# The low parts of the first FFN's down weights made on GpSimd instead of VectorE, with new step orders for four engines

### What does this kernel compute?

```python
def body(acc, ew):                       # one of 8 experts of ffn0
    e, wu, wd = ew                       # wu 256x128, wd 128x256
    w_t = jnp.sum(jnp.where(sel == e, top_scores, 0.0), axis=-1)
    xe = xf * w_t[:, None]
    h = jnp.square(jax.nn.relu(xe @ wu.T))
    return (acc + h @ wd.T, None)
```

### What does the change do?

GpSimd gets a fourth list of steps, `split_lo` of ffn0 for its down chunks; VectorE keeps the up chunks. The one semaphore `lo_done` of a layer becomes two, one for up and one for down. In attention, four semaphores that ordered VectorE's own instructions give way to the stream's `link` semaphore, with as many waits. All four tables of `TURNS` are rewritten, over their whole length; only the first row of three of them is shown.

```diff
 TURNS = {
     "vector": (
-        "004003333333330333303121000200021000331000201001111111111011010011100010010001100000000001101111111111111111"
+        "004033033003300023131002100001001101210011101211101101011100000011000100000000010111011111111111111110000001"
...
     "scalar": (
-        "002222020220200000100000130300031011131101111111011131010000013133111111000000000000000000100111011111110111"
+        "020220002200022010000012000031013111031111111010111100130000111111110000000000000030000100111101111110111111"
...
     "gpsimd": (
-        "001000212110000021221111100200002020022121211221111010100011100010000201020011100101001111111111000001111100"
+        "030333130333001110000012111110000000022011111102111221022002201122210100000200220100110010010111111111110000"
...
@@ ffn_pe
-            pe.wait_ge(f.lo_done, 2 * (j // f.nb) + 1)
+            pe.wait_ge(f.up_lo_done, j // f.nb + 1)
...
-            pe.wait_ge(f.lo_done, 2 * (j // f.nb) + 2)
+            pe.wait_ge(f.down_lo_done, j // f.nb + 1)
@@ attn_dve
-            v.tensor_tensor(w.top[:, :, here], w.top[:, :, here], nulls, ALU.max).then_inc(s.top_ready, 1)
-            dve.wait_ge(s.top_ready, half + 1)
+            link(v.tensor_tensor(w.top[:, :, here], w.top[:, :, here], nulls, ALU.max))
...
@@ split_lo
-        def split_lo(eng, v, f):
+        def split_lo(eng, v, f, which):
             for _, n, _, (raw, hi, lo) in chunks(f):
+                if n % 2 not in which:
+                    continue
                 yield
                 eng.wait_ge(f.hi_done, n + 1)
...
-                v.tensor_tensor(lo[:, halves[1], :], raw[:, halves[1], :], hi[:, halves[1], :].bitcast(fp32), ALU.subtract).then_inc(f.lo_done, 1)
+                v.tensor_tensor(lo[:, halves[1], :], raw[:, halves[1], :], hi[:, halves[1], :].bitcast(fp32),
+                                ALU.subtract).then_inc(f.down_lo_done if n % 2 else f.up_lo_done, 1)
@@ block.vector
-                    + [prepare(), split_lo(dve, v, f0), constants()])
+                    + [prepare(), split_lo(dve, v, f0, (0,)), constants()])
@@ block.gpsimd
-                    + [split_lo(pool, nc.gpsimd, f1)])
+                    + [split_lo(pool, nc.gpsimd, f1, (0, 1)), split_lo(pool, nc.gpsimd, f0, (1,))])
```

More of the change, by code:

```diff
@@ L90 @@
     "vector": (
-        "004003333333330333303121000200021000331000201001111111111011010011100010010001100000000001101111111111111111"
-        "100000010011100000010001000100101110011101110101100001101001000110000111101001000111000110101111001001100100"
-        "110001110001100000010101101011101110011111110011101111110001100010000110001000100101001001111010010110111101"
-        "111111111"),
+        "004033033003300023131002100001001101210011101211101101011100000011000100000000010111011111111111111110000001"
@@ L95 @@
+        "001110001000100000010010111010101111010110001100100101100010011101000101010001101001111100100111001010011100"
+        "010010000001010110110110011111110111110011101111000110001000010101001010100010101111011010111011101110110110"
+        "1"),
     "scalar": (
-        "002222020220200000100000130300031011131101111111011131010000013133111111000000000000000000100111011111110111"
-        "111101101001000010000000100001101110111011111010111000010000010000100001010011010001100101101111011100110000"
@@ L98 @@
-        "111111111111110111100000000000000000000010010111111111110111111111101010000100000001000000101010001001110011"
-        "10010111101111111111111111"),
+        "020220002200022010000012000031013111031111111010111100130000111111110000000000000030000100111101111110111111"
+        "101013100010300100100000001001011110111011013110101100100000010100010101000010011000010110011110100111001010"
+        "111111111111110111100000000000000001000010100111101111111011111111011010000100000100010001100100010010111111"
@@ L100 @@
+        "10111011111101011011101101"),
     "gpsimd": (
-        "001000212110000021221111100200002020022121211221111010100011100010000201020011100101001111111111000001111100"
-        "1000000001010111111111"),
+        "030333130333001110000012111110000000022011111102111221022002201122210100000200220100110010010111111111110000"
+        "011111001000000111010111011011"),
     "tensor": (
-        "000000000000120000000000001001000001000101110111111111111011111111111111101000010000000010010011100001010011"
@@ L105 @@
[L105 to L109, removed]
+        "000000000000000012000100000100000100111001110111011111111010111111111111101000010000000010001110010000111010"
@@ new lines @@
+        "010100100101010001110111000111001111011101111011010101100100100001010000010000000000010010010011111011011111"
+        "011101110111110101100110010000000000100001100000100101000100100010110011100101010000001001001011111110110111"
+        "110111111000011111100111101001111111100101000001000110100010011010101010110111010111101011001110011111011101"
+        "101010010100010100000000000100010010000010010000111001000110111111001101101111101110111101001111111011011011"
+        "10011101110111101"),
@@ L469 @@
 ATTN_SEMS = ("proj_psum proj_copied rotary_step qkv_ready hi_staged lo_staged slots_clear stage_ready null_prod null_score "
-             "kq_psum kq_copied s1_full s1_read top_ready slot_step slots_ready max_psum q2_ready s2_full s2_biased p_raw "
-             "from_pool pv_done o_copied ob_psum null_in for_pool fin_step rows_biased att_ready aT_psum aT_ready out_psum")
+             "kq_psum kq_copied s1_full s1_read slots_ready max_psum q2_ready s2_full s2_biased p_raw "
+             "from_pool pv_done o_copied ob_psum null_in for_pool rows_biased att_ready aT_psum aT_ready out_psum")
 HALF_HEADS = H // 2
@@ L755, in attn_pool, with attn_dve @@
             v.tensor_tensor(at[:, T:HC], at[:, T:HC], f.bias_k(h, P), ALU.add).then_inc(s.from_pool, 1)
-def attn_dve(nc, dve, s, g, f, n, b):
+def attn_dve(nc, dve, s, g, f, link, n, b):
     w, v = s.attn, nc.vector
@@ L778, in place_maxima @@
             nulls = w.null_s[:, :].rearrange("p (t h) -> p t h", h=H)[:, :, here]
-            v.tensor_tensor(w.top[:, :, here], w.top[:, :, here], nulls, ALU.max).then_inc(s.top_ready, 1)
-            dve.wait_ge(s.top_ready, half + 1)
-        v.tensor_scalar(at[:, :, :, KQ:KQ + 1], top, -1.0, None, ALU.mult).then_inc(s.slot_step, 1)
-        dve.wait_ge(s.slot_step, 2 * b + half + 1)
+            link(v.tensor_tensor(w.top[:, :, here], w.top[:, :, here], nulls, ALU.max))
+        link(v.tensor_scalar(at[:, :, :, KQ:KQ + 1], top, -1.0, None, ALU.mult))
         v.scalar_tensor_tensor(out=at[:, :, :, KQ + 1:KQ + 2], in0=top, scalar=-1.0, in1=at[:, :, :, KQ:KQ + 1].bitcast(fp32),
@@ L826, in attn_dve @@
         yield
-        dve.wait_ge(s.top_ready, 2)
         v.tensor_tensor(w.null_d[:, :], w.null_s[:, :], w.top[:, :, :].rearrange("p t h -> p (t h)"), ALU.subtract).then_inc(s.null_in, 1)
@@ L845, in attn_dve @@
         v.tensor_tensor(w.num[:, :, :, :], num, w.nulls[:, :, :, :], ALU.add)
-        v.tensor_tensor(w.den[:, :, :], den, w.null_p[:, :].rearrange("p (t h) -> p t h", h=H), ALU.add).then_inc(s.fin_step, 1)
-        dve.wait_ge(s.fin_step, 1)
+        link(v.tensor_tensor(w.den[:, :, :], den, w.null_p[:, :].rearrange("p (t h) -> p t h", h=H), ALU.add))
         num, den = w.num[:, :, :, :], w.den[:, :, :]
-    v.reciprocal(w.rden[:, :, :], den).then_inc(s.fin_step, 1)
-    dve.wait_ge(s.fin_step, 2 if f.null else 3)
+    link(v.reciprocal(w.rden[:, :, :], den))
     v.tensor_tensor(heads(w.att[:, :, :]), num, w.rden[:, :, :].unsqueeze(3).broadcast_to([P, ST, H, HD]), ALU.mult).then_inc(s.att_ready, 1)
@@ L909, in ffn_layer @@
             return group(layer=layer, nb=nb, nj=E * nb // 2, other_nj=E * other_nb // 2, up=up, up_hi=up[1], up_lo=up[2],
-                         down=down, down_hi=down[1], down_lo=down[2], hi_done=sem(f"{name}_hi"), lo_done=sem(f"{name}_lo"),
+                         down=down, down_hi=down[1], down_lo=down[2], hi_done=sem(f"{name}_hi"), up_lo_done=sem(f"{name}_up_lo"), down_lo_done=sem(f"{name}_down_lo"),
                          loaded=[sem(f"load_{name}_{n}") for n in range(2 * E * nb // (2 * nb))], chunk=2 * nb, **own)
@@ L1122, in _ @@
             in_turn("vector", [of_stream(s, dve, lambda s, f, n, c: ffn_dve(nc, dve, s, g, f, links[s.number], n, c),
-                               lambda s, f, n, b: attn_dve(nc, dve, s, g, f, n, b), before) for s in streams]
-                    + [prepare(), split_lo(dve, v, f0), constants()])
+                               lambda s, f, n, b: attn_dve(nc, dve, s, g, f, links[s.number], n, b), before) for s in streams]
+                    + [prepare(), split_lo(dve, v, f0, (0,)), constants()])
         @block.scalar
```

### Where does the old version spend its time?

How to read it: one execution, slowest core, us unless ns; L and a number is a source line. 1 busy time by engine, 2 the same in 40 slices (tenths; PEclk the granted TensorE clock), 3 DMA queues, 4 the chain that set the end, 5 groups by cost and what they waited for, 6 DMA issues and landing times.

```text
span 297.8 us, 5928 instructions; the slowest of 8 cores (295.5 to 297.8 us)
## 1 busy us (share of the span) xinstructions
PE 262.1 (88%) x1992; PEld 225.5 (76%) x1992; DVE 216.9 (73%) x776; ACT 195.3 (66%) x397; POOL 146.4 (49%) x189
## 2 busy tenths in 40 slices
PE   2399698878899879989999999978989599999995
PEld 1399588557566669789999999937556388999995
DVE  3799776589734467788878778967986549888672
ACT  2586798675574459588758768418658637689572
POOL 2033087831899406043657996333314406556752
PEclk9999779675555599999999999977556759999998
DMA  7889980000000000000599960000000000000000
GB/s 150 192 168 196 339 142 15 1 1 2 0 3 0 0 2 1 2 0 1 85 136 137 136 77 3 0 0 2 2 0 2 1 0 2 1 2 1 2 19 20
DMA packets 15711, 13.75 MB, mean 46 GB/s; under 512 B 1904, under 2 KB 13632, under 8 KB 15680
## 3 DMA queue, kind: packets, MB, share of 16 engines
q1 hardware_dynamic: 15680, 13.36, 25.6%
HBM read 12.04 MB, written 1.31 MB: 45 GB/s over the span
## 4 chain that ended last, share of the span: by engine, by line
PE 64%; DVE 10%; ACT 6%; SPq 6%; issue 4%; POOL 4%; DMA 4%; DVEq 0%; ACTq 0%; POOLq 0%
PE s_banks L232 7%; PE s_banks L262 6%; PE s_banks L534 6%; PE s_banks L234 6%; PE s_banks L233 6%; PE s_banks L256 6%; PE s_banks L257 6%; DMA ffn_down_raw<-in_down 4%; PE s_banks L590 3%; PE s_banks L541 3%; DVE s_junk L765 2%; PE s_banks L242 2%; SPq L1010 2%; PE s_banks L552 2%; PE s_banks L562 2%
## 5 line engine op out<-in xcount | busy, mean ns | idle before, releaser
L363 POOL TENSOR_TENSOR s_h_lo<-s_h,s_h_hi 128x512 fp32r<-128x512 f32 x56 | 75.5, 1357 | 79.5 <-ACT s_h L345 76.1
L340 ACT ACTIVATE s_h_hi<-s_scaled 128x512 fp32r<-128x512 f32 x96 | 59.7, 630 | 20.4 <-DVE s_scaled L391 12.7
L391 DVE SCALAR_TENSOR_TENSOR s_scaled<-s_banks,b,s_wb 128x256 f32<-128x256 f32 x128 | 54.1, 476 | 11.9 <-PE s_banks L234 11.1
L232 PE MATMUL s_banks<-s_x_hi,ffn_up_hi 128*128 128x256 f32 x192 | 58.6, 305 | 4.7 <-DVE ffn_up_lo L1025 4.1
L233 PE MATMUL s_banks<-s_x_lo,ffn_up_hi 128*128 128x256 f32 x192 | 56.0, 292 | 0.0
L234 PE MATMUL s_banks<-s_x_hi,ffn_up_lo 128*128 128x256 f32 x192 | 56.0, 291 | 0.0
L256 PE MATMUL s_banks<-s_h_hi,ffn_down_hi 128*128 128x256 f32 x192 | 50.6, 287 | 0.0
L257 PE MATMUL s_banks<-s_h_hi,ffn_down_lo 128*128 128x256 f32 x192 | 49.4, 281 | 0.0
L345 ACT ACTIVATE s_h<-s_scaled 128x512 f32<-128x512 f32 x76 | 47.2, 622 | 0.0
L232 PEld LDWEIGHTS s_banks<-s_x_hi,ffn_up_hi 128*128 128x128 f32 x192 | 38.6, 201 | 6.8 <-issue 4.9
L262 PE MATMUL s_banks<-s_h_lo,ffn_down_hi 128*128 128x256 f32 x192 | 39.0, 286 | 3.0 <-DVE s_h_lo L401 2.9
(11 more groups left out here) (162 smaller groups left out, 518.3 us busy)
## 6 DMA issues: line engine op xcount, KB each, us to landing
ffn_up_raw<-in_up SPq DMA_DIRECT2D x4, 512.0 KB, 12.0
ffn_down_raw<-in_down SPq DMA_DIRECT2D x4, 512.0 KB, 12.3
table_k<-curves_dram SPq DMA_DIRECT2D x16, 128.0 KB, 6.9
table_q<-curves_dram SPq DMA_DIRECT2D x16, 128.0 KB, 9.8
ffn_up_raw<-in_up SPq DMA_DIRECT2D x4, 256.0 KB, 7.2
ffn_down_raw<-in_down SPq DMA_DIRECT2D x4, 256.0 KB, 8.2
curves_dram<-s_curves SPq DMA_DIRECT2D x4, 256.0 KB, 14.5
wqkv<-in_wqkv SPq DMA_DIRECT2D x2, 192.0 KB, 3.5
```

The lines of the kernel that those rows point to most:

```text
L232: mm(u, f.up_hi[:, k, :], m.x_hi[:, :], start=True, stop=False)
L340: nc.scalar.activation(m.h_hi[:, j % NH, :], m.scaled[:, j % NS, :], rounded).then_inc(s.hi_full, 1)
L363: nc.gpsimd.tensor_tensor(m.h_lo[:, j % NH, :], m.h[:, j % NH, :], m.h_hi[:, j % NH, :].bitcast(fp32), ALU.subtract).then_inc(s.lo_pool, 1)
L391: i = v.scalar_tensor_tensor(out=m.scaled[:, j % NS, k * T:(k + 1) * T], in0=s.ps[:, j % NU, k * T:(k + 1) * T], scalar=f.b1[:, 2 * j + k: ...
```

### How fast was the old version?

| what | before |
|---|---|
| time, median of 3 runs | 299.01 us (299.0 to 300.08) |
| span of the profiled execution, slowest core | 297.8 us |
| spans of the 8 cores | 295.5 to 297.8 us |
| TensorE matmul busy (share of the span) | 262.1 us (88%) |
| VectorE busy | 216.9 us (73%) |
| ScalarE busy | 195.3 us (66%) |
| GpSimd busy | 146.4 us (49%) |
| chain of work that ended last: TensorE, VectorE, DMA | 64%, 10%, 4% |
| of that chain, the DMA ffn_down_raw<-in_down | 4% |

### What did the forecast say?

The prediction took VectorE and TensorE as full from 16 to 24 us, with TensorE slack from 24 to 32 us. It summed 299.0 - 1.5 (VectorE) - 1.0 (ScalarE) = 296.5 us, range 292.5 to 300.6 us.

### What happened to the run time?

Slower: a run takes 10.2% more time than it did.

The kernel after takes 329.72 us (median of 4 runs, 328.66 to 330.3) against 299.0 us before: a ratio of 1.102, with a 95% interval of 1.099 to 1.106. It is 30.7 us slower. The spans of its eight cores are 318.1 to 328.4 us.

The account below looks back on a forecast made before the run.

Parts of the forecast that it names:

- The rest of the tables: Rest of the rewritten tables: 270 us of work changed, no instruction added or dropped; counted as 0, with a wide error.
- VectorE gives up 3.3 us: First 30 us: eight down low parts, 3.3 us, leave VectorE; half counted, from 24 to 32 us, some 1.5 us gained.
- A little added: First 30 us: eight halves on GpSimd take 5 to 6 us, with a little added where VectorE works beside it.
- ScalarE's wait for the second FFN's down weights: ScalarE's order: first turns for these weights move from places 25 and 27 to 28 and 32; 1 of 1.8 us gained.
- The strongest way to the other side: Later stages: late input to one stream's step holds up the other; five waits of 0.6 us each give 301 us.

### Why was the prediction wrong?

The prediction was 296.5 us with a range of 292.5 to 300.6 us, and a chance of 0.21 for slower by over 0.5%. Measured were 329.7 us. The main cause: the rewritten step orders place VectorE's SBUF-to-SBUF instructions behind the start of GpSimd's subtractions, and most of those that meet one last until it has ended. With the new orders alone, and all the work on its old engines, the kernel took 332.0 us (median of two runs), with VectorE busy 29.4 us longer for the same instructions. With GpSimd's subtractions replaced by fills of nearly the same length, which read nothing, the distance between new and old orders fell from 30.7 to 8.1 us. So some 22 us hang on GpSimd's reads; part of them came by way of TensorE, which idled more and stood at its lower clock for 6.8, 8.6 and 3.4 us of three stages, against 0.8, 1.7 and 0 before.

Step by step:

- *The rest of the tables reorders 270 us of work with no instruction added or dropped; it was put at 0.* This is the step that failed. The same instructions took longer because of what ran beside them. A cast of 80 columns in the gate went from 201 to 708 ns, a multiplication of 16 columns from 176 to 780 ns, the low part of an activation from 816 to 996 ns, while the scaling that reads PSUM stayed at 476 ns. Many of the small ones form the chain by which the gate works out the experts' weights, in which each waits for the one before, and the stage's scaling for the last: 16.3 us were lost by the end of the second ffn0 stage and 26.3 by the end of the first ffn1 stage. The trace of before held the sign: the activation's low part stood at a mean of 816 ns, where it takes 686 ns when GpSimd fills instead of subtracting.
- *VectorE gives up 3.3 us, and next to nothing is put on a path; worth 1.5 us.* Wrong in sign. The eight halves took GpSimd 6.4 us, somewhat above the 5 to 6 us estimated, and only some of them fell in its long wait, which ended at 18.9 us in the kernel before. With this move alone the kernel took 302.0 us, 3 us more than before: VectorE was busy 2.3 us longer, though it had 3.3 us less to do, and two small steps in the gate took 0.82 and 0.81 us instead of 0.29 and 0.28 beside the moved halves, so that the first scaled step began at 16.8 instead of 15.2 us on that core. "A little added" was put on GpSimd's side of the meeting; most of it was on VectorE's. In the new orders the move cost nothing visible (329.7 us with it, 332.0 without).
- *ScalarE's wait for the second FFN's down weights becomes shorter; worth 1 us.* The waits were misread: of the 2.9 us, 1.1 us were for a chunk of the first FFN, and only the 1.8 us for the second. That wait is gone, as forecast, but ScalarE also came to that chunk 8 us later (38.3 instead of 30.1 us), and no gain from it is visible in a stage that lost 7.1 us; no run changed this table alone. The same table put the split of the first weights ahead of the gate's exponential, behind a load: ScalarE waited up to 3.6 us for it, and the exponential started at 7.2 to 10.0 us, by core, instead of 7.0 to 7.5. It seems to have cost something in the first stage: the three cores without this wait ended it at 54.9 to 57.4 us, the other five at 58.7 to 60.2. It is hardly the main part of the 7.1 us, as with fills of nearly the same length on GpSimd the wait was there too (up to 5.2 us) and the new orders lost 0.4 us there.
- *The strongest way to the other side: an engine takes a step whose input is late; 301 us.* It named the right part of the change, the new orders, but not the main mechanism, and a fifteenth of the size. How much such waits cost alone stays open: the 8.1 us left between the two orders with fills are about the most that they can be, since VectorE's casts still collide there (VectorE is busy 222.1 us against 212.4, with 3.3 us less work). Nearly all of what is left came in the first ffn1 stage (4.9 us) and the second ffn0 stage (1.7 us).

The Trainium skill, page "SBUF — State Buffer", section "Who interferes with whom", says that VectorE and GpSimd share one pair of SBUF ports, that an instruction with two SBUF inputs contends with a GpSimd instruction that reads SBUF but not with one that only writes, that casts and `tensor_scalar` in a two-port mode contend with either, and that the one that issues second waits for the whole of the other. The traces agree with what follows from it: 488 to 243 ns for the first kind once GpSimd only wrote, 430 ns for the cast beside fills, all 59 lengthened instructions started second, and ends within 0.1 us of each other where three of them met three of GpSimd's. The ports themselves no trace shows. The old orders keep the two engines apart better: about 6 us of lengthening in 299.

### What carries over to other kernels?

An instruction's time in a profile holds only for what ran beside it. Before work moves between VectorE and GpSimd, or an order that interleaves them is rewritten, compare the mean of each SBUF-to-SBUF group with its minimum (816 against 677 ns for the activation's low part here), and charge a small VectorE instruction with the rest of the GpSimd instruction that it may meet, 1.3 us here, and not with its own 0.2 us. Chains of small dependent VectorE instructions are the worst place for it. What follows, though no run here tried it: put GpSimd's long instructions beside VectorE work that reads PSUM, and don't trust an order that was worked out with fixed durations: a cast in the gate took 0.2 or 1.2 us here by what ran beside it.

### What did the runs show of the hardware that was not expected?

- The size of it: 33 us more of lengthening on VectorE (6 to 39 us) with no instruction added. 22.6 of the 30.7 us at the end of the kernel went away when GpSimd filled instead of subtracting.
- Who lost. In the kernel before the meetings went both ways: GpSimd's lengthened instructions add up to 6.6 us (one activation took 1.96 us instead of 1.28), about as much as VectorE's. In the kernel after GpSimd's add up to 7.4 us and VectorE's to 39 us. In both kernels every lengthened instruction, of either engine, started behind one of the other's: 20 and 22 of GpSimd's, 20 and 59 of VectorE's. The order of steps decides which engine starts first, and so which pays.
- Records that end together. On the slowest core of the kernel after, VectorE shows a cast of 2.43 us, which took 223 ns before:

```profile
52.50 2.43 DVE L1107 CAST b_split<-b_sum 80x128 fp32r<-80x128 f32 x1
53.60 1.33 DVE L401 TENSOR_TENSOR s_h_lo<-s_h,s_h_hi 128x512 fp32r<-128x512 f32 x1
54.20 1.28 DVE L386 SCALAR_TENSOR_TENSOR s_scaled<-s_banks,s_wb 128x512 f32<-128x512 f32 x2
```

GpSimd ran a subtraction from 52.30 to 53.60 us and then five fills without a gap to 54.85 us. VectorE's next instruction starts at 53.60 us, as the subtraction ends, and the one behind it 0.6 us later, its usual distance; yet the cast, that next instruction and the first of the two scalings, which reads PSUM, all end at 54.93 us. So the cast kept VectorE from its next step for 1.1 us, not for 2.4, and what held the three ends until the fills were over the trace doesn't show. An instruction's own length overstates the wait in such a place: by VectorE's busy time, which counts overlapping records once, the lengthening grew by 31 us (244.7 - 216.9 + 3.3) and not by 33.
